# Writing out the loop over batches and replacing the barrier between rounds by single waits in a two-layer decoder kernel

## The edit

The hardware loop becomes straight code: each engine runs the steps of phase A for batches 0 to 3 as one stream and the preparation and the steps of phase R for batches 0 to 3 as another. `BESIDE` is now one table for the whole program; it repeats the old order three times, with the old preparation ahead and zeros for the last R behind. The drains, `round_done` and its waits are gone. In their place stand waits for single producers: the quantiser waits for the normalised rows of attention 0, and the first write of the next batch's output tile waits for the store of the one before. The sync engine no longer waits for each store except the last one, and it now fetches the next x and the input weights, four steps ahead of the end of phase A, and the context of phase R at the start of R.

```diff
-        def tokens(dram, b): return dram[bass.ds(b, 1), :, :].rearrange("b (t p) d -> p (b t) d", p=P)
+        def tokens(dram, b): return dram[b, :, :].rearrange("(t p) d -> p t d", p=P)
...
-        def scalar_ahead(act, b):
-            act.wait_ge(at0.proj_ps.sem, at0.proj_ps.at(b, 0))
-            load_x(act, b)
-            load_win(act)
-            load_ctx(act, b - 1, at1)
...
         def quantise_tokens(dve, b, n, links, p):
-            if n == 1:
+            if n == 0:
+                dve.wait_ge(ln_at0.ready.sem, ln_at0.ready.at(b, 2 * p + 2))
+            else:
                 dve.wait_ge(xln_ready.sem, xln_ready.at(b, 2 * p + 2))
...
                         norm_stats(dve, b, links, res, norm, d)
+                        if d == 1 and n == 0 and b > 0:
+                            dve.wait_ge(st_out.sem, st_out.at(b - 1))
...
         def sync_a(sp, b):
-            for _ in range(TAIL + ATT):
+            for _ in range(TAIL + ATT - 4):
+                yield
+            if b + 1 < B:
+                sp.wait_ge(at0.proj_ps.sem, at0.proj_ps.at(b))
+                load_x(sp, b + 1)
+                load_win(sp)
+            for _ in range(4):
                 yield
...
         def sync_r(sp, b):
+            if b == 0:
+                sp.wait_ge(w_tern.sem, len(TERN))
+            else:
+                sp.wait_ge(at1.kv_ps.sem, at1.kv_ps.at(b - 1))
+            load_ctx(sp, b, at1)
             for _ in range(R_STEPS - 1):
                 yield
             sp.wait_ge(ln_ready.sem, ln_ready.at(b))
             sp.dma_start(tokens(out, b), xcur[:, :, :]).then_inc(st_out.sem, 16)
-            sp.wait_ge(st_out.sem, st_out.at(b))
-            sp.sem_inc(passed.sem, 1)
+            if b == B - 1:
+                sp.wait_ge(st_out.sem, st_out.at(b))
             yield
...
-        def run(eng, prepare, phase_a, phase_r, ahead=None, ahead_last=None):
-            def close():
-                eng.drain().then_inc(round_done.sem, 1)
-
-            both(phase_a(eng, 0, False), prepare(eng), BESIDE_PREPARE)
-            close()
-            with eng.Fori(1, B) as b:
-                if ahead:
-                    ahead(eng, b)
-                eng.wait_ge(round_done.sem, round_done.at(b, 0))
-                both(phase_a(eng, b, True), phase_r(eng, b - 1), BESIDE)
-                close()
-            if ahead_last:
-                ahead_last(eng, B - 1)
-            eng.wait_ge(round_done.sem, 5 * B)
-            alone(phase_r(eng, B - 1), R_STEPS)
+        def run(eng, prepare, phase_a, phase_r):
+            def stream_a():
+                for b in range(B):
+                    yield from phase_a(eng, b)
+
+            def stream_r():
+                yield from prepare(eng)
+                for b in range(B):
+                    yield from phase_r(eng, b)
+
+            both(stream_a(), stream_r(), BESIDE)
```

More of the change, by code:

```diff
@@ L271, in decoder @@
         passed = signal("passed")
-        round_done = signal("round_done", 5)
         a_v, a_a, a_g = signal("a_vector_link", 31), signal("a_scalar_link", 2), signal("a_gpsimd_link", 6)
@@ L323, in ts @@
             return slice(t * n, (t + 1) * n)
[L325 to L328, removed]
+        BESIDE = (5, 0, 8, 6, 12, 28, 30, 37, 0, 2, 1, 1, 0, 3, 4, 0, 1, 1, 2, 4, 1, 1, 0, 1, 1, 2, 3, 1, 0, 0, 2, 0, 0,
[12 rows of a table added]
         PREPARE = len(TERN) + 2
@@ L332, in tokens @@
         def tokens(dram, b):
-            return dram[bass.ds(b, 1), :, :].rearrange("b (t p) d -> p (b t) d", p=P)
+            return dram[b, :, :].rearrange("(t p) d -> p t d", p=P)
         def tensor_setup(pe):
@@ L652, in scalar_setup, with load_x @@
             act.wait_ge(a_set.sem, 1)
-        def load_x(act, b):
-            act.dma_start(xin, tokens(w["x"], b)).then_inc(ld_x.sem, 16)
+        def load_x(eng, b):
+            eng.dma_start(xin, tokens(w["x"], b)).then_inc(ld_x.sem, 16)
         def load_win(eng):
@@ L661, in load_ctx @@
             for k in range(2):
-                eng.dma_start(at.ctxT[:, :, ts(k, CTX)], w["ctxT"][bass.ds(b, 1), :, :].rearrange("b (k p) c -> p (b k) c", p=P)).then_inc(at.ld_ctx.sem, 16)
-        def scalar_ahead(act, b):
-            act.wait_ge(at0.proj_ps.sem, at0.proj_ps.at(b, 0))
-            load_x(act, b)
-            load_win(act)
-            load_ctx(act, b - 1, at1)
+                eng.dma_start(at.ctxT[:, :, ts(k, CTX)], w["ctxT"][b, :, :].rearrange("(k p) c -> p k c", p=P)).then_inc(at.ld_ctx.sem, 16)
         def scalar_prepare(act):
@@ L1090, in vector_norm_apply, with vector_a @@
             last.then_inc(ready.sem, 1)
-        def vector_a(dve, b, with_r):
+        def vector_a(dve, b):
             links = Links(dve, a_v, b)
@@ L1150, in vector_a @@
             dve.wait_ge(ld_res.sem, ld_res.at(b))
-            if with_r:
+            if b > 0:
                 dve.wait_ge(ff_sum.sem, ff_sum.at(b - 1, T))
@@ L1461, in decoder @@
         A_STEPS = PROLOGUE + 2 * (SCAN_STEPS + 2) + TAIL + ATT
-        assert len(BESIDE) == R_STEPS and sum(BESIDE) == A_STEPS
+        assert len(BESIDE) == PREPARE + 1 + B * R_STEPS and sum(BESIDE) == B * A_STEPS
         def both(a, r, beside):
@@ L1470, in both @@
             assert next(a, None) is None and next(r, None) is None
-        def alone(steps, n):
-            k = sum(1 for _ in steps)
-            assert k == n, (k, n)
-        def run(eng, prepare, phase_a, phase_r, ahead=None, ahead_last=None):
-            def close():
-                eng.drain().then_inc(round_done.sem, 1)
-            both(phase_a(eng, 0, False), prepare(eng), BESIDE_PREPARE)
-            close()
-            with eng.Fori(1, B) as b:
-                if ahead:
-                    ahead(eng, b)
-                eng.wait_ge(round_done.sem, round_done.at(b, 0))
-                both(phase_a(eng, b, True), phase_r(eng, b - 1), BESIDE)
-                close()
-            if ahead_last:
-                ahead_last(eng, B - 1)
-            eng.wait_ge(round_done.sem, 5 * B)
-            alone(phase_r(eng, B - 1), R_STEPS)
+        def run(eng, prepare, phase_a, phase_r):
[7 more added lines that the diff above has]
+            both(stream_a(), stream_r(), BESIDE)
         block = es.enter_context(nc.Block())
@@ L1497, in _ @@
             sync_setup(sp)
-            run(sp, sync_prepare, lambda e, b, r: sync_a(e, b), sync_r)
+            run(sp, sync_prepare, sync_a, sync_r)
         @block.gpsimd
@@ L1502, in _ @@
             gpsimd_setup(pool)
-            run(pool, gpsimd_prepare, lambda e, b, r: gpsimd_a(e, b), gpsimd_r)
+            run(pool, gpsimd_prepare, gpsimd_a, gpsimd_r)
         @block.scalar
@@ L1507, in _ @@
             scalar_setup(act)
-            run(act, scalar_prepare, lambda e, b, r: scalar_a(e, b), scalar_r, scalar_ahead, lambda e, b: load_ctx(e, b, at1))
+            run(act, scalar_prepare, scalar_a, scalar_r)
         @block.vector
@@ L1517, in _ @@
             tensor_setup(pe)
-            run(pe, tensor_prepare, lambda e, b, r: tensor_a(e, b), tensor_r)
+            run(pe, tensor_prepare, tensor_a, tensor_r)
 def constants():
```

## What the kernel has to compute

```python
# per batch, x is 512 x 256
x = layernorm(x + selective_scan_mixer_0(rmsnorm(x)))   # 16 states x 512 channels, a scan over 512 tokens
x = layernorm(x + cross_attention_0(x, ctx))
x = layernorm(x + gated_feed_forward_0(x))               # quantised, inner size 1024
x = layernorm(x + mixer_1(x))                            # convolution, gate, scan with a fixed decay
x = layernorm(x + linear_cross_attention_1(x, ctx))
x = layernorm(x + feed_forward_1(layernorm(x)))          # quantised, inner size 1024
```

## Baseline

| quantity | value |
|---|---|
| time, median of 3 runs | 1491.94 us (1484.05 to 1494.16) |
| time of the profiled execution | 1484.08 us |
| span in the profile | 1482.3 us |
| PE busy | 1001.2 us (68%) |
| DVE busy | 1157.8 us (78%) |
| ACT busy | 593.4 us (40%) |
| POOL busy | 552.6 us (37%) |
| DMA moved | 58.41 MB, mean 39 GB/s |
| stretch 262 to 590 us (round 1) | DVE busy 280.17 of 328 us, PE 239.89 |
| stretch 600 to 929 us (round 2) | DVE busy 281.38 of 329 us, PE 239.50 |
| stretch 590 to 600 us (a change of rounds) | DVE busy 1.86 of 10 us, PE 0, DMA share 0.61, granted TensorE clock 0.50 |
| stretch 1272 to 1480 us (R of batch 3) | DVE busy 114.10 of 208 us, PE 127.86, granted clock 0.70 |

### Its profile

One profiled execution on the slowest core, in us unless ns is written; L12 is line 12 of the kernel. 1 busy time (PEld: TensorE's weight loads), 2 busy tenths in 40 slices (PEclk: granted clock), 3 DMA queues, 4 the chain that ended last, 5 costly groups with the idle time before them and its releaser, 6 DMA issues.

```text
span 1482.3 us, 13011 instructions
## 1 busy us (share of the span) xinstructions
PE 1001.2 (68%) x3592; PEld 541.8 (37%) x3610; DVE 1157.8 (78%) x1832; ACT 593.4 (40%) x866; POOL 552.6 (37%) x465
## 2 busy tenths in 40 slices
PE   4355668737877967546867977545877987359753
PEld 2112235313434635213434635212434555135522
DVE  3699975769999787669999887578999978546465
ACT  3743322474243145474233246365233336241214
POOL 0166620023455354024455445015255446000046
PEclk9678789769998998768999997776998998659865
DMA  9403000030040001030030000130030000000000
GB/s 333 152 0 114 0 18 19 29 115 1 1 113 1 19 0 34 28 116 1 0 114 0 18 1 1 62 116 1 0 114 0 5 14 1 18 0 0 1 1 15
DMA packets 39443, 58.41 MB, mean 39 GB/s; under 512 B 8498, under 2 KB 19828, under 8 KB 39364
## 3 DMA queue, kind: packets, MB, share of 16 engines
q1 hardware_dynamic: 34260, 51.73, 11.1%
q10 hardware_dynamic: 5104, 5.77, 1.2%
HBM read 55.13 MB, written 2.36 MB: 39 GB/s over the span
## 4 chain that ended last, share of the span: by engine, by line
issue 38%; POOL 20%; DVE 19%; PE 16%; ACT 4%; DMA 2%; POOLq 1%; DVEq 0%; SPq 0%; ACTq 0%
POOL ring L947 9%; DVE G L1145 7%; PE Y L406 5%; POOL work L1006 2%; POOL rs_r L900 1%; DMA out<-xcur 1%; DVE work L1276 1%; POOL work L1007 1%; POOL yacc L952 1%; DVE xc L1176 1%; PE R L537 1%; POOL rs_r L899 1%; DVE work L1287 1%; POOL rs_a L900 1%; PE R L486 1%
## 5 line engine op out<-in xcount | busy, mean ns | idle before, releaser
L947 POOL TENSOR_TENSOR ring<-bc,u 128x1024 f32<-128x1024 f32 x128 | 303.4, 2372 | 256.5 <-DVE G L1145 237.8
L406 PE MATMUL Y<-xc,ident 128*128 128x512 f32 x512 | 286.0, 689 | 147.0 <-DVE yacc L1183 74.1
L1145 DVE TENSOR_TENSOR_SCAN G<-G,ring 128x512 f32<-128x512 f32 x256 | 298.9, 1213 | 0.0
L758 ACT ACTIVATE G<-delta,a_neg 128x512 f32<-128x512 f32 x256 | 167.4, 682 | 272.4 <-DVE xc L1176 272.3
L406 PEld LDWEIGHTS Y<-xc,ident 128*128 128x128 f32 x512 | 102.4, 218 | 287.4 <-issue 120.1
L1176 DVE TENSOR_TENSOR xc<-G,bc 128x1024 f32<-128x1024 f32 x128 | 156.3, 1221 | 8.3 <-PE Y L406 5.0
L899 POOL TENSOR_TENSOR rs_r<-mv_r,eps 128x1 f32<-128x1 f32 x80 | 20.6, 257 | 346.3 <-DVE mv_r L1258 345.6
L598 PE MATMUL R<-gate_q,work 128*128 128x512 bf16 x56 | 22.9, 486 | 75.0 <-DVE work L1335 73.1
L624 PE MATMUL R<-ident_h,work 128*128 128x128 bf16 x256 | 27.2, 271 | 62.8 <-ACT work L847 62.1
L365 PE MATMUL G<-bc 128*128 128x512 f32 x128 | 64.1, 650 | 4.4 <-ACT bc L703 3.6
L1334 DVE SCALAR_TENSOR_TENSOR work<-work,R 128x512 f32<-128x512 f32 x32 | 21.9, 685 | 56.4 <-ACT work L858 56.4
(11 more groups left out here) (230 smaller groups left out, 2198.3 us busy)
## 6 DMA issues: line engine op xcount, KB each, us to landing
bc<-bc_rows SPq DMA_DIRECT2D x64, 512.0 KB, 6.4
bc<-in0T_in ACTq DMA_DIRECT2D x3, 1024.0 KB, 8.4
yacc<-x_in ACTq DMA_DIRECT2D x4, 512.0 KB, 3.6
work<-w_in SPq DMA_DIRECT2D x2, 1024.0 KB, 12.6
delta<-x_in SPq DMA_DIRECT2D x4, 512.0 KB, 3.6
out<-xcur SPq DMA_DIRECT2D x4, 512.0 KB, 5.3
bc<-in0T_in SPq DMA_DIRECT2D x1, 1024.0 KB, 6.3
work<-gate_in SPq DMA_DIRECT2D x1, 1024.0 KB, 8.3
```

What stands on the lines that cost most here:

```text
L406: last = PE.matmul(Y[:], ident[:], prod[:, s % 2, i, :], start=at == 0 and i == 0, stop=at == 3 and i == 1)
L758: A.activation(G[:, s % 2 * 2 + i, :], delta[:, j, :], ACT.Exp, scale=a_neg[:, j, n:n + 1]).then_inc(da_ready.sem, 1)
L947: G_.tensor_tensor(ring[:, s % 2, :, :], bc[:, slot:slot + 2, 0, :], u[:, j:j + 1, :].to_broadcast([P, 2, S]), ALU.mult).then_inc(dbu_read ...
L1145: last = V.tensor_tensor_scan(bank, bank, ring[:, s % 2, i, :], 0.0, ALU.mult, ALU.add)
```

## On the chip

Run time went down by 1.6%.

| quantity | before | after |
|---|---|---|
| median of the timed runs | 1490.21 us (4 runs) | 1464.97 us (4 runs, 1464.01 to 1467.19) |
| ratio, with its 95% interval | | 0.9844 (0.9813 to 0.9875) |
| span of the profiled execution | 1482.3 us | 1462.4 us |
| instructions executed | 13011 | 11484 |
| DVE busy, PE busy | 1157.8, 1001.2 us | 1155.3, 1010.7 us |

The kernel is faster by 1.25 to 1.87%. VectorE's busy time hardly moves, so what went is idle time.

A forecast was written before the change was run, and what follows sets the result against it. The prediction took the output's store to bound the kernel at changes of rounds: 20.0 + 6 = 26 us, less about 1 us for new waits, took 1491.94 to 1467 us; with some overlap 1465 us, range 1452 to 1477.

The forecast's parts named there:

- its largest term: At changes of rounds: VectorE's 20.0 us of barrier waits in three places, each ended by the sync engine's drain, all removed.
- Nothing moved is on the path: At changes of rounds: the two 16-engine loads were ahead of the barrier before and stay there.
- The 6 us for engines that start earlier: At four changes: x fetched without ScalarE's drain ahead, TensorE idle less; 1 to 2 us each, 6 us in all.
- 1 us for new waits: Cost of the new waits, about 1 us, taken off the 26 us gain.
- the rest for overlap: Some of the other engines' overlap may add to the 25 us gain, moving the forecast from 1467 to 1465 us.
- The strongest rival: Straight code issues TensorE's weight loads worse: 38 us cost, about 1503 us; chance of slower by over 1%: 0.03.

## Review

### Why the time was as predicted, and which reasons were wrong

The change saved 22 to 25 us (1464.97 us, against 1490.21 us in the four runs beside it and about 1487 us in 17 later ones; the two profiles differ by 19.9 us), all of it, as far as the two profiles show, at the changes of rounds. The main cause has two parts: the return to the top of the hardware loop, and the wait for the output's store in the barrier. Writing the loop out, with barrier, store wait and fetches as before, took 10.5 us off (1477.06 against 1487.55 us), moving the store wait alone 7.9 us (1479.2 against 1487.12 us), and both together 20.5 us (1467.01 against 1487.55 us). The return itself can be timed in the profile of the kernel before: VectorE's queue took 6.1 and 6.2 us from the loop's branch to its next instruction.

VectorE's idle time at the three changes that follow a store splits the same way: 20.0 us before, 9.2 with the loop written out, 12.7 with the store wait moved, 1.9 with both, none after the whole change. So 10.8 us (20.0 - 9.2, or 12.7 - 1.9) belong to the loop, 7.3 us to the store wait (20.0 - 12.7, or 9.2 - 1.9), and 1.9 us to the barrier as such. By these idle times the loop is the larger part; a second profile of the kernel before had 18.5 us in place of 20.0, which leaves that order (9.3 and 5.8 us). The run times alone do not rank the two: their ratios to the kernel before, 0.9928 (0.9909 to 0.9947) and 0.9926 (0.9902 to 0.995), cannot be told apart.

Point by point:

- The total of 1465 us was right, and so was its largest term: 20.0 us of VectorE's waits for the sync engine were to go, and all went. That the sum met the measured time so closely was in part luck, as the point on the 6 us says.
- The reason given for that term was half right. The prediction took the store's landing for what bounds a change of rounds, because the wait names the sync engine. That engine came last, but behind it VectorE was also returning to the top of the loop, and was back only 1.5 and 2.2 us before the store landed. With the store wait moved away in the kernel before, VectorE still stood still for 6.1 and 5.8 us at the two returns, with no releaser in the profile, and 0.8 us where the loop is left. With the same loads it stood still for 0.62 us in straight code, and for 0.32 us at the way into the loop.
- "Nothing moved is on the path", said of the loads of x and the input weights, was wrong for the kernel before. The loop delayed ScalarE's order for x by 2.7 us (2.8 us after its last operation against 0.14 us in straight code), so the 1.7 MB of loads were still running when the store was ordered, and the store took 7.7 and 8.5 us. With the loop written out alone it took 3.0 us, and at the change without an x to load it took 2.9 us before as well. What the prediction read as the price of a store was, for some 5 us of 8, time behind the loads that the loop had made late.
- Which engine fetches made no measurable difference in straight code with the barrier: fetches by the sync engine gave 1466.46 us and by ScalarE 1467.01 us. The changed kernel without the barrier was not run with ScalarE's fetches.
- The 6 us for engines that start earlier, less 1 us for new waits, did not show: outside the idle times at the changes of rounds, the rounds of the two profiles sum to 0.8 us more after the change. ScalarE does start on the next x before the old round has ended, but VectorE runs through the change of rounds without idle time, so nothing more was to be gained there. The prediction took 27 us off 1491.94 us (25 by its sum, the rest for overlap), the median of three runs; later runs of the kernel before had medians of 1486.5 to 1487.6 us, from which some 22 us were saved. A term that did not come and a start some 5 us too high cancelled.
- The strongest rival, that straight code issues worse and costs up to 38 us, did not come true. TensorE's weight loads did wait longer on issue, as it had feared (the whole span, us, times, longest; 120.1 us before), but that did not reach the path: the second round took 331.2 us after and 331.3 us before, and all rounds together 0.8 us more.

```profile
PEld Y L414 <- issue: 175.1, 289, 8.6
```

What in the loop's return takes the time is shown only in part. It is not the loop's arithmetic: the branch took 0.06 us and the register operation behind it 0.05 us, and the 6 us lie between the two. While VectorE stood there in the kernel with its store wait moved, the instruction queues moved no packet from 594 to 598 us, when ScalarE's loads filled the DMA engines, and four packets from 598 to 601 us, when it started again. That fits a reload of code queued behind the data, but the packets do not say which engine they are for, and no run took VectorE's return without the loads. ScalarE's return, 2.4 us from its branch to its next instruction, ran ahead of them, with no data packet from 584 to 588 us. The two engines with the fewest instructions in a round, SyncE with 43 and GpSimd with 227, came back in 0.2 to 0.3 us; ScalarE has 335 and VectorE 810 (counted in the trace from branch to branch). The Trainium skill says, in "Runtime: NRT & Kernel Launch", section "Instruction fetch mechanics", that instructions are fetched in sequence ahead of use, and that a taken branch whose target lies outside the small window held forces a DMA fetch before execution goes on. The traces agree in that the time goes with the branch taken and that the two shortest rounds escape it: with the store wait moved, VectorE stood still for 6.1 and 5.8 us at the two returns, 0.8 us at the exit and 0.62 us in straight code. That what it waits for is a fetch of code, no run here shows by itself.

### What to carry to other kernels

A wait names only what came last. Two limits that end some 2 us apart hide one another, so take each away alone before crediting the gain to one of them. Around the back edge of a hardware loop (its jump to the top), look up each queue's branch and the instruction after it, in the view of the loop's line: the time between them is the return, also where another wait hides it. Look too for engines that are idle without a releaser and for orders of transfers that go out some us after their engine's last operation. A barrier whose engines have nothing to wait for is cheap (0.62 us of VectorE's idle time at a change of rounds, 1.5 us over the whole kernel here); a transfer that lands inside it is what costs.

### What the runs showed of the hardware that had not been expected

- From the branch of a loop to an engine's next instruction at its top, in the kernel before: VectorE 6.1 and 6.2 us while 2.2 MB of loads and store ran, ScalarE 2.4 us with no data moving, GpSimd and SyncE 0.2 to 0.3 us. TensorE's branch itself lasted 3.4 and 3.6 us. Where the loop is left, ScalarE's next order came 0.03 us after its branch.
- A store of 512 KB on one queue, ordered 2.7 us behind the first of 1.7 MB of loads on the other, had no packet for 3.5 us and landed after 8.5 us (the kernel before with its store wait moved); ordered 5.3 us behind it, it landed in 3.0 us.
